# A mixture-of-experts kernel: gathered token rows transposed by DMA in 2-byte halves instead of on TensorE

**Profiler page.** One profiled execution on the slowest core, in us unless ns is written; L12 is line 12 of the kernel. 1 busy time (PEld: TensorE's weight loads), 2 busy tenths in 40 slices (PEclk: granted clock), 3 DMA queues, 4 the chain that ended last, 5 costly groups with the idle time before them and its releaser, 6 DMA issues.

```text
span 1236.6 us, 17462 instructions
## 1 busy us (share of the span) xinstructions
PE 1226.4 (99%) x6182; PEld 1024.2 (83%) x6182; DVE 847.7 (69%) x1373; ACT 471.4 (38%) x776; POOL 280.6 (23%) x386
## 2 busy tenths in 40 slices
PE   9999999999999999999999999999999999999998
PEld 7888788888899998888888888888878888788887
DVE  5554545787687777666666656677788787777865
ACT  5323332311156666555555544541232232123121
POOL 3577777000111112111111111005012200400200
PEclk9999999999999999999999999999999999999999
DMA  9698977222576777666666675279759658866552
GB/s 331 210 332 285 354 282 270 74 97 102 212 255 226 248 257 249 214 211 204 207 212 207 210 264 172 93 259 355 243 178 328 222 161 287 280 185 209 186 169 94
DMA packets 111684, 276.32 MB, mean 223 GB/s; under 512 B 11794, under 2 KB 11922, under 8 KB 106994
## 3 DMA queue, kind: packets, MB, share of 16 engines
q1 hardware_dynamic: 61410, 153.20, 35.0%
q10 hardware_dynamic: 35808, 64.63, 15.8%
q0 software_dynamic: 14384, 57.42, 13.9%
HBM read 206.53 MB, written 68.68 MB: 223 GB/s over the span
## 4 chain that ended last, share of the span: by engine, by line
PE 86%; DVE 1%; issue 1%; ACT 1%; POOL 0%; POOLq 0%; DVEq 0%; ACTq 0%
PE bank_h L980 36%; PE bank_o L980 21%; PE bank_h L1234 12%; PE bank_t L1234 9%; PE bank_t L957 2%; PE bank_h L1116 2%; PE bank_t L980 0%; PE bank_o L898 0%; PE bank_t L1080 0%; PE bank_t L888 0%; PE bank_h L1186 0%; DVE rawp L2060 0%; POOL raw L778 0%; DVE h_sb L1989 0%; POOLq L815 0%
## 5 line engine op out<-in xcount | busy, mean ns | idle before, releaser
L980 PE MATMUL bank_h<-x_hi,w_hi 128*128 128x512 f32 (+1 forms) x704 | 254.9, 362 | 0.2
L980 PE MATMUL bank_h<-x_hi,w_lo 128*128 128x512 f32 (+1 forms) x704 | 247.5, 352 | 0.0
L980 PE MATMUL bank_h<-x_lo,w_hi 128*128 128x512 f32 (+1 forms) x704 | 247.1, 351 | 0.0
L980 PE MATMUL bank_o<-wp_hi,h_hi 128*128 128x512 f32 (+1 forms) x433 | 176.1, 407 | 1.9 <-DVE res L2125 1.3
L846 POOL DMA_INDIRECT rows<-xf_rows,token_of x71 | 69.3, 977 | 478.6 <-PE bank_t L957 360.6
L980 PE MATMUL bank_o<-wp_lo,h_hi 128*128 128x512 f32 (+1 forms) x433 | 174.4, 403 | 0.0
L980 PE MATMUL bank_o<-wp_hi,h_lo 128*128 128x512 f32 (+1 forms) x433 | 173.7, 401 | 0.0
L980 PEld LDWEIGHTS bank_h<-x_hi,w_lo 128*128 128x128 f32 x704 | 133.2, 189 | 18.5
L980 PEld LDWEIGHTS bank_h<-x_hi,w_hi 128*128 128x128 f32 x704 | 133.4, 189 | 16.4 <-DVE x_lo L1810 1.1
L980 PEld LDWEIGHTS bank_h<-x_lo,w_hi 128*128 128x128 f32 x704 | 133.6, 190 | 14.9
L1948 DVE TENSOR_TENSOR w_lo<-raw,w_hi 128x640 fp32r<-128x640 f32 (+1 forms) x116 | 93.3, 834 | 23.8 <-ACT w_hi L1318 23.8
(11 more groups left out here) (269 smaller groups left out, 2455.9 us busy)
## 6 DMA issues: line engine op xcount, KB each, us to landing
raw<-ew SPq DMA_DIRECT2D x29, 1408.0 KB
w_early<-late_up ACTq DMA_DIRECT2D x81, 256.0 KB
slot_rows<-res SPq DMA_DIRECT2D x32, 512.0 KB, 3.3
rawp<-ewp SPq DMA_DIRECT2D x29, 512.0 KB
x_hi<-late_up ACTq DMA_DIRECT2D x54, 256.0 KB
x_lo<-late_up ACTq DMA_DIRECT2D x54, 256.0 KB
late_up<-raw POOLq DMA_DIRECT2D x7, 1792.0 KB, 7.1
xt_in<-xf_transposed SPq DMA_DIRECT2D x11, 1024.0 KB, 7.8
```

The costliest lines, as they stand in the source:

```text
L980: mm = pe.matmul(dst, a, m, start=(first and i == 0), stop=(last and i == 2))
```

**Timings so far.**

| | before |
|---|---|
| median of 3 runs | 1236.56 us (1236.34 to 1237.34) |
| span of the profiled execution | 1236.6 us |
| TensorE busy | 1226.4 us (99%) |
| VectorE busy | 847.7 us (69%) |
| ScalarE busy | 471.4 us (38%) |
| GpSimd busy | 280.6 us (23%) |
| DMA, mean over the span | 223 GB/s |
| TensorE transposes of gathered rows (line 957) | 284, mean 272 ns, busy 76.2 us |

**Computes.**

```python
xf = einsum('bct,bcd->bdt', x, weights[subjects]).reshape(-1, 512)
probs = softmax(xf @ gate_w.T)
top_p, top_i = top_k(probs, 2)
h = silu(einsum('nc,efc->enf', xf, fc1)) * einsum('nc,efc->enf', xf, fc2)      # 8 experts, f = 352
y = einsum('ne,enc->nc', combine(top_p, top_i), einsum('enf,ecf->enc', h, proj))
shared = silu(xf @ s1.T) * (xf @ s2.T) @ sproj.T                                 # f = 1408
out = x + y + sigmoid(xf @ shared_gate_w.T) * shared
```

**Change tried.** The row-major copy in DRAM is kept as 1,024 halves of 2 bytes: all low halves of a row, then all high halves. ScalarE makes that order in the front stage by a copy of each tile, and its queue stores all tiles. GpSimd gathers into a ring of two places. SyncE's queue issues a DMA transpose of 2-byte elements from one place in SBUF to another for each gathered row. VectorE joins the halves to 4-byte words, from which ScalarE and VectorE make the `hi` and `lo` parts, now from SBUF. TensorE's transposes of rows are gone. The first two joins of a tile stand after the second hidden chunk of the tile before. A constant of the routing is broadcast, not stored whole, to make room. The diff, cut to its core:

```diff
-    xf_dram = nc.dram_tensor("xf_rows", (TOKENS, C), F32, kind="Internal").ap()
+    xf_dram = nc.dram_tensor("xf_rows", (TOKENS, 2 * C), U16, kind="Internal").ap()
...
+        xf_planes = [wblk[:, :, :].rearrange("p u n -> p (u n)").bitcast(U16),
+                     maps[:, :, :].rearrange("p s d -> p (s d)").bitcast(U16)]
+        turned_at = [rows[:, 2 + u, :].bitcast(U16) for u in range(RING2)]
+        whole_at = [wblk[:, :, :].rearrange("p u n -> p (u n)"), x_whole]
+        def halves_of(a):
+            return a.bitcast(U16).rearrange("p (c h) -> p h c", h=2)
...
+            def turn_row(row):
+                u = row % RING2
+                sp.wait_ge(ex.rows_loaded[u], 16 * (row // RING2 + 1))
+                at_least(sp, ex.joined, row - RING2 + 1)
+                sp.dma_start_transpose(turned_at[u].rearrange("p (q t) -> p q t", t=P), rows[:, u, :].bitcast(U16)
+                                       ).then_inc(ex.turned[u], 16)
...
             load_expert(0, 0)
+            for row in range(2):
+                turn_row(row)
             load_expert(1, 1)
...
                 merged = KINDS[i] == "S"
+                for row in turns(i)[:RING2]:
+                    turn_row(row)
                 for t in range(i, i + 1 + merged):
                     next_load(t)
+                for row in turns(i)[RING2:]:
+                    turn_row(row)
                 for t in range(i, i + 1 + merged):
                     store_rows(t)
...
-                at_least(pool, ex.t_done, row - 3)
-                pool.indirect_dma_start(rows[:, row % 4, :], None, xf_dram,
+                at_least(pool, ex.turned[row % RING2], 16 * (row // RING2))
+                pool.indirect_dma_start(rows[:, row % RING2, :].bitcast(U16), None, xf_dram,
...
-                for k in ks:
-                    m = pe.transpose(bank_t[row % 2][:, k * P:(k + 1) * P], rows[:, row % 4, k * P:(k + 1) * P], ident)
...
+            def front_planes(t, k, stores):
+                act.wait_ge(frow_ready, t + 1)
+                act.wait_ge(frow_stored[k % 2], 16 * stores)
...
+                copy(xf_planes[k % 2].rearrange("p (h c) -> p h c", h=2), halves_of(rows[:, k % 4, :])).then_inc(planes_ready, 1)
+                act.wait_ge(planes_ready, t + 1)
+                nc.scalar.dma_start(xf_dram[bass.ds(t * P, P), :], xf_planes[k % 2]).then_inc(frow_stored[k % 2], 16)
...
+            def join_row(row):
+                at_least(dve, ex.x_lo, row - RING2 + 1)
+                dve.wait_ge(ex.turned[row % RING2], 16 * (row // RING2 + 1))
+                nc.vector.tensor_copy(halves_of(whole_at[row % 2]), turned_at[row % RING2].rearrange("p (h c) -> p h c", h=2)
+                                      ).then_inc(ex.joined, 1)
...
+            def whole_rows(rows):
+                for n, row in enumerate(rows):
+                    rest_row(row)
+                    if n + RING2 < len(rows):
+                        join_row(rows[n + RING2])
...
                     split_w(i + 1, u, pieces, single)
                     if not first:
                         expert_hidden(i, at)
-                split_w(i + 1, u, (5,))
-                for row in turned_early(i):
-                    rest_row(row)
-                split_w(i + 1, u, (6,))
+                    if at == 1:
+                        first_joins(turned_early(i))
+                whole_rows(turned_early(i))
+                split_w(i + 1, u, (5, 6))
```

More of the change, by code:

```diff
@@ L33 @@
 U32 = mybir.dt.uint32
+U16 = mybir.dt.uint16
 P = 128
@@ L65 @@
 TS = 256
+RING2 = 2
 HALVES = 2 * TOKENS // P + E - 1
@@ L119 @@
 _at = 0
-for _name, _n in (("ident", P), ("before", P), ("rev", E * TILES), ("col", P), ("pidx", 1),
+for _name, _n in (("ident", P), ("before", P), ("rev", E), ("col", P), ("pidx", 1),
                   ("choice_tile", CHOICES), ("thr", THR), ("key", XT), ("single_key", XT)):
@@ L185, in build_program @@
         w_early = sb("w_early", [P, 3 * SLOT], F32R)
+        x_whole = sb("x_whole", [P, C], F32)
         flat3 = lambda a: a[:, :, :].rearrange("p a b -> p (a b)")
@@ L201, in row_x, with fetched @@
             return ((x_hi, x_lo) if KINDS[i] == "Q" else ex_x)[part][:, :, r * P:(r + 1) * P]
-        def turned(row):
-            return bank_t[row % 2][:, :].rearrange("p (k t) -> p k t", k=2 if KINDS[TILE_OF[row]] == "S" else KC)
+        xf_planes = [wblk[:, :, :].rearrange("p u n -> p (u n)").bitcast(U16),
[4 more added lines that the diff above has]
+            return a.bitcast(U16).rearrange("p (c h) -> p h c", h=2)
+        def fetched(row):
+            return whole_at[row % 2].rearrange("p (k t) -> p k t", k=2 if KINDS[TILE_OF[row]] == "S" else KC)
         def tile_x(part, i):
@@ L231, in u_folded, with turns @@
             return maps[:, :, :].rearrange("p s d -> p (s d)") if KINDS[i] == "Q" else h_sb[:, 3 * TS:4 * TS]
+        def turns(i):
+            return turned_late(i) + turned_early(i + 1) if KINDS[i] == "S" else turned_early(i)
         def turned_early(i):
@@ L358, in build_program @@
         frow_ready = sem("frow_ready")
-        frow_stored = [sem(f"frow_stored{i}") for i in range(4)]
+        planes_ready = sem("planes_ready")
+        frow_stored = [sem(f"frow_stored{i}") for i in range(2)]
         ft_done = sem("ft_done")
@@ L406, in build_program @@
         ex = Ffn("ex")
-        ex.t_done = sem("ex_t_done")
+        ex.turned = [sem(f"ex_turned{u}") for u in range(RING2)]
+        ex.joined = sem("ex_joined")
         ex.u_ready = sem("ex_u_ready")
@@ L459, in all_xf_stored @@
         def all_xf_stored(eng):
-            for u in range(4):
-                eng.wait_ge(frow_stored[u], 16 * (TILES // 4))
+            for u in range(2):
+                eng.wait_ge(frow_stored[u], 16 * (TILES // 2))
         def all_y_stored(eng):
@@ L502, in front_load @@
                 sp.dma_start(x_tiles[:, u, :], x_rows[bass.ds(t * P, P), :]).then_inc(fx_loaded[u], 16)
-            def front_store(t, u):
-                sp.wait_ge(frow_ready, t + 1)
-                sp.dma_start(xf_dram[bass.ds(t * P, P), :], rows[:, u, :]).then_inc(frow_stored[u], 16)
             def front_store_xt(t, u):
@@ L513, in lead_store @@
             def lead_store(t):
-                front_store(t, t)
                 sp.wait_ge(fxt_ready, t + 1)
@@ L594, in _ @@
                 lead_store(t)
+            for u in range(2):
+                sp.wait_ge(frow_stored[u], 16 * (LEAD // 2))
             load_res(0, 0)
@@ L678, in _ @@
                         load_late_x(0, t)
+            for row in turned_early(XT - 2):
+                turn_row(row)
             sp.wait_ge(late.up_stored, 16 * LATE)
+            sp.wait_ge(ex.joined, HALVES)
             for p in (P1, P6, P7):
@@ L843, in gather_row @@
             def gather_row(row):
-                at_least(pool, ex.t_done, row - 3)
-                pool.indirect_dma_start(rows[:, row % 4, :], None, xf_dram,
+                at_least(pool, ex.turned[row % RING2], 16 * (row // RING2))
+                pool.indirect_dma_start(rows[:, row % RING2, :].bitcast(U16), None, xf_dram,
                                         bass.IndirectOffsetOnAxis(token_of[:, HALF_OF[row]:HALF_OF[row] + 1].bitcast(U32), 0),
-                                        ).then_inc(ex.rows_loaded[row % 4], 16)
+                                        ).then_inc(ex.rows_loaded[row % RING2], 16)
             for row in range(HALVES):
@@ L859, in gather_slots @@
                                             ).then_inc(picked_in[u], 16)
-            for u in range(4):
-                pool.wait_ge(ex.rows_loaded[u], 16 * ((HALVES + 3 - u) // 4))
-            pool.wait_ge(ex.t_done, HALVES)
+            pool.wait_ge(ex.joined, HALVES)
             pool.wait_ge(ex.h_lo, 3 * XT)
@@ L949, in front_slot_map, with product @@
                         ).then_inc(cond_done, 1)
[L951 to L955, removed]
-                for k in ks:
-                    m = pe.transpose(bank_t[row % 2][:, k * P:(k + 1) * P], rows[:, row % 4, k * P:(k + 1) * P], ident)
[L958 to L974, removed]
+            def product(dst, stat, moving, first, last):
                 (sh, sl), (mh, ml) = stat, moving
@@ L980, in product @@
                     mm = pe.matmul(dst, a, m, start=(first and i == 0), stop=(last and i == 2))
-                    if small:
-                        small(i)
                 return mm
@@ L1097, in _ @@
             shared_step(0, FULL + 1, at({2: [rank_products]}))
[L1098 to L1102, removed]
             shared_step(0, FULL + 2, None, at({1: table(0)}))
             shared_step(0, FULL + 3, at({0: table(1), 1: table(2), 2: table(3), 3: table(4)}), at({1: table(5)}))
-            shared_step(0, BLOCKS - 1, at({0: table(6), 1: table(7)}), at({1: [first_turns]}))
+            shared_step(0, BLOCKS - 1, at({0: table(6), 1: table(7)}))
             def up_slice(i, at, h, k):
@@ L1143, in expert_down @@
```

(63 more changed lines are left out.)

**Outcome.** The edit cost 3.7% of the run time.

The changed kernel took 1282.97 us (median of 4 runs, 1281.25 to 1285.40) beside 1236.95 us: a ratio of 1.037, with a 95% interval of 1.0354 to 1.0385. It is 46 us slower. The profiled execution has a span of 1280.3 us.

The account below looks back on a forecast made before the run. TensorE was taken to bound the kernel where the change acts (busy 154.83 of 155 us). Small tiles 8, large tiles -24 + 6, sum -10 us, gave 1227 us, range 1200 to 1262.

Parts of the forecast that it names:

- +8 us in the small tiles: Small tiles of two rows (22 rows with the first tiles): about 0.7 us lost in each, 8 us in all.
- -24 + 6 us in the large ones: Large tiles, 49 rows: longer down products hide two joins; up to 24 us saved, perhaps 6 us given back.
- nothing in the front stage: Front stage: ScalarE's extra copies should be hidden; no term in the sum.
- What TensorE would save: 284 transposes of gathered rows leave TensorE: about 0.12 us of pitch each, at most about 34 us.
- The joins: On VectorE, one per row: about 1.1 us each, 78 us for 71; two precede a small tile's third hidden chunk.
- the 6 us for the ring and the late fifth row: Large tiles: a ring of two rows and late transfers for the fifth row give back perhaps 6 us.
- The prediction's strongest rival: Every tile: DMA transposes wait behind weight loads, VectorE stands at joins, hidden chunks late; near 1262 us; slower overall 0.38.

**Why the prediction was wrong.**

The prediction was 1227 us, by a sum of +8 us in the small tiles (of two gathered rows), -24 + 6 us in the large ones and nothing in the front stage; the measured time is 1282.97 us, 46 us more than before.

**The main cause.** Transposes that TensorE did in passing became transfers that stand in series with others: SyncE issues them in order between the store of finished rows and the next expert's weight load, and a ring of two places makes a row's gather and transpose wait for those of earlier rows. With the same transposes and joins, but rings of three and four places and the transposes issued ahead of SyncE's wait for the store, the kernel took 1238.97 us: 44 of the 46 us are gone. Neither cure does it alone: with the transposes issued ahead in the ten small tiles only, it took 1272.61 us, with the deeper rings only, 1263.88 us. With the transposes left out, and a ring of four places, it took 1228.5 us. In the profiles of the changed kernel and the kernel before, the ten small tiles lost 15.5 us, the seven pairs (a tile of one row with a tile of four) 20.6 us and the front 8.3 us. With both cures the expert stages together took 450.3 us, 11.7 us less than before; in that profile the front, which no cure touched, was 18.6 us late.

**What TensorE would save was right.** The estimate was 0.12 us for each interleaved transpose, 34 us in all. Where nothing waits, it shows: the stretch of the last three large and two small tiles, in which 64 transposes had stood, took 128.5 us before and 121.3 us in both the kernel without transposes and the one with both cures. That is 7.2 us, or 0.11 us each.

**The joins were mis-sized, and given the wrong part.** They were put at 1.1 us each from a copy of 256 elements of 4 bytes; they take 0.75 us, with 0.64 us from start to start. The prediction had a small tile lose 0.7 us because the joins stand ahead of its last hidden chunk. The steady tile did lose 0.45 us (13.24 to 13.7), but not by the joins: with the two transposes issued before the store, or left out, it takes 12.9 us, less than before. So the late weight load costs 0.8 us, and the joins, by estimate, take back about 0.6 us of the 1 us that TensorE saves. Up to the ninth tile's store the small tiles had lost 4.7 us; the other 10.9 us of their 15.5 were lost at the step to the pairs, where TensorE's weight loads waited 11.2 us at a stretch for the rows. There gathers of 7.8 and 7.1 us and the transposes between them follow one another, and the last transpose stands behind a store. This wait was still 8.5 us with the transposes issued ahead alone, 10.5 us with the deeper rings alone, and 3.8 us with both.

**The step that failed most is the 6 us for the ring and the late fifth row.** The pairs were to save TensorE's transposes and give a little back; instead they took 20.6 us more than before. Of a pair's 35 us, against 32.6 us before, TensorE is idle for 3.1 us while the fifth row goes through transpose, gather and transpose, 11.4 us from the first row's join to the fifth's; then it runs about 3 us mostly at the lower clock, 1.2 GHz (granted 0.55 over 2.7 us), so that 24 matmuls take 5.5 us instead of 4.1. With the transposes left out the pairs took 186.1 us instead of 215.7: what was put at 6 us for all large tiles measured 29.6 us in the pairs alone. Deeper rings, in an unchanged order, brought them to 197.3 us; with the order they took 188.2 us. The prediction saw the ring, but did not add up the durations of its turn.

**The way to the slower side was half seen.** The prediction's strongest rival had transposes waiting behind weight loads in SyncE's queue, with VectorE standing at the joins, and 1262 us. VectorE did wait at the joins, 32 us in all. In the small tiles the queue went the other way round: loads waited behind transposes, because one transpose occupies SyncE for about 1.5 us and a plain load mostly for 0.33 to 0.40 us. The Trainium skill's page "Advanced Engine Details and Errata", in its section on the X-Bar Transpose (TRN2), says that transposing DMAs are as fast as regular ones. With that rule the trace agrees for the landing (median 3.7 us for 256 KB, where the groups of plain 256 KB loads have medians of 2.9 to 6.1 us) and not for the issue.

**The front was not free.** ScalarE's copies of 1.05 us into halves were taken as hidden, without a number. The front ended at 357.4 us instead of 349.1. Without the copies in its loop it ended at 351.9 us, earlier than in any of the six profiles with them (354.3 to 367.7 us); from the changed kernel that is 5.5 us, but one profile of each does not size it, as the scatter is larger. Part of the way is seen: the copies and their stores stand ahead of the transposed tile's store, and VectorE waited 34.4 us in all for those stores to land, against 15.6 us before. With the transposed store issued first this wait fell to 1.6 us, yet the front still ended at 354.3 us. TensorE, which needs VectorE's copies of the transposed tiles, waited 9.9 and 9.0 us for them in the two profiles whose fronts ended at 366.0 and 367.7 us, and 3.4 to 4.5 us in the three that ended at 354.7 to 357.4; what makes it vary is open. So is the start of the front, which was not tried: without the copies in the loop TensorE was busy for 25.9 us of the first 30, against 28.2 before.

**What to carry to other kernels.**

When work moves from an engine to transfers, write down the whole turn of its ring (free place, gather, transpose, join, split) in durations, and compare it with the time between the first and the last row that is wanted; the engines' busy shares did not show it here. Then look at what the issuing queue waits for, and put the new transfers ahead of a wait and not behind it, above all where a load that a later step needs comes after them. The deeper ring needed only buffers that were unused in that stage.

**What the runs showed of the hardware.**

- A DMA transpose of 128 x 1,024 halves occupied SyncE for 1.23 us at least and 1.52 us at the median in the changed kernel; it landed 3.1 to 6.6 us after issue. With deeper rings and the transposes issued ahead everywhere the medians were 2.93 us on SyncE and 6.0 us to landing (at most 10.6).
- A gather of 256 KB landed in 3.2 us at best, 7.0 us at the median and 8.7 us at most in the changed kernel; a ring that is deep enough for the first is not for the last. With the DMA transposes left out the median was 3.7 us.
- VectorE copied 1,024 halves, written with a step of two halves, in 0.75 us, while a cast of 256 words of 4 bytes took 0.29 us; the pace per element can't be carried from one to the other. ScalarE took 1.05 us for its copy into halves.
- In the ten tiles of two rows the DMA share was 1.01 at 294 GB/s with deeper rings and the transposes issued ahead, and 0.74 at 255 GB/s with the transposes left out; the stretch was still only 3.2 us longer with them.
- After an idle time of 3.1 us TensorE's granted clock was 0.55 over the next 2.7 us, that is mostly at its lower level (1.2 GHz), and 1.00 in the stretch that begins some 6 us after the work began again; the matmuls were back at a pitch of 0.17 us after some 4 us.
